# Attention scores from two float32r parts, two heads per product, in three shared two-bank PSUM units

**Profile.** How to read it: one execution, slowest core, us unless ns; L and a number is a source line. 1 busy time by engine, 2 the same in 40 slices (tenths; PEclk the granted TensorE clock), 3 DMA queues, 4 the chain that set the end, 5 groups by cost and what they waited for, 6 DMA issues and landing times. The chain is left out here.

```text
span 2582.1 us, 45077 instructions
## 1 busy us (share of the span) xinstructions
PE 2427.4 (94%) x13088; PEld 982.8 (38%) x13088; DVE 1676.8 (65%) x3382; ACT 1400.1 (54%) x2950; POOL 423.0 (16%) x836
## 2 busy tenths in 40 slices
PE   7995599999999999999999999999999899999999
PEld 4552133333333333333333333333333255656566
DVE  5775588888878888788888788888887011111111
ACT  4441066676766766666676676767767721111110
POOL 5550411010111101011110111101111140303000
PEclk9996599999999999999999999999999999999999
DMA  6999902240413405043140422404000121222210
GB/s 213 295 292 222 140 22 35 44 72 7 73 26 54 71 6 74 10 68 50 30 74 5 73 29 51 72 6 73 6 8 9 43 93 66 82 65 65 65 65 32
DMA packets 135325, 179.78 MB, mean 70 GB/s; under 512 B 14450, under 2 KB 115204, under 8 KB 133060
## 3 DMA queue, kind: packets, MB, share of 16 engines
q1 hardware_dynamic: 132356, 171.91, 31.0%
q0 software_dynamic: 1248, 4.28, 0.5%
q10 hardware_dynamic: 1504, 0.92, 0.1%
HBM read 108.77 MB, written 68.16 MB: 69 GB/s over the span
## 5 line engine op out<-in xcount | busy, mean ns | idle before, releaser
L710 ACT ACTIVATE pr<-sc 128x512 f32<-128x512 f32 (+3 forms) x2560 | 1175.2, 538 | 606.5 <-PE sc L750 602.5
L822 DVE CUSTOM_DVE_ANT_0 ring<-ring,mask 128x640 f32<-128x640 f32 (+7 forms) x1024 | 901.4, 908 | 143.9 <-PE ring L732 129.0
L732 PE MATMUL ring<-ks,qs 96*128 96x512 bf16 (+3 forms) x2752 | 722.9, 347 | 62.5 <-DVE mx L822 25.6
L750 PE MATMUL sc<-qs,ks 99*128 99x512 bf16 (+3 forms) x2560 | 735.2, 354 | 31.3 <-ACT pr L710 13.3
L766 PE MATMUL pv<-pr,vq 128*32 128x512 f32 (+3 forms) x5120 | 604.7, 545 | 14.0 <-POOL pr L683 14.0
L820 DVE TENSOR_REDUCE mx<-ring 128x1 f32<-128x896 f32 (+4 forms) x512 | 489.2, 956 | 122.5 <-PE ring L732 114.6
L683 POOL TENSOR_SCALAR_AFFINE_SELECT pr<-pr 128x256 f32<-128x256 f32 x512 | 209.0, 408 | 1525.2 <-ACT pr L710 1520.3
L750 PEld LDWEIGHTS sc<-qs,ks 99*128 99x128 bf16 x2560 | 212.6, 98 | 586.1 <-ACT pr L710 436.5
L732 PEld LDWEIGHTS ring<-ks,qs 96*128 96x128 bf16 x2752 | 224.4, 99 | 465.3 <-DVE mx L822 185.0
L1031 DVE TENSOR_TENSOR y<-ps_y,x_res 128x256 f32<-128x256 f32 x64 | 27.2, 425 | 440.7 <-PE ps_y L986 440.7
L948 ACT ACTIVATE g<-ps_h,b1c 128x512 f32<-128x512 f32 x128 | 88.0, 687 | 391.4 <-PE ps_h L965 391.4
(11 more groups left out here) (64 smaller groups left out, 857.3 us busy)
## 6 DMA issues: line engine op xcount, KB each, us to landing
qk_scr<-parts SPq DMA_DIRECT2D x64, 384.0 KB, 4.8
qs<-qk_scr SPq DMA_DIRECT2D x96, 256.0 KB, 8.8
ks<-qk_scr SPq DMA_DIRECT2D x96, 256.0 KB, 19.1
v_scr<-vp SPq DMA_DIRECT2D x64, 256.0 KB, 4.6
vq<-v_scr SPq DMA_DIRECT2D x16, 1024.0 KB, 25.5
x_in<-in_x SPq DMA_DIRECT2D x16, 512.0 KB, 4.9
xnT_scr<-xnT SPq DMA_DIRECT2D x16, 512.0 KB, 2.8
zn_scr<-zn SPq DMA_DIRECT2D x64, 128.0 KB, 1.8
```

Source lines behind the costliest of these rows:

```text
L710: nc.scalar.activation(pr[h // 2][s % 2][:, h % 2, q0:], sc[bank(u, s, h)][:, q0:], ACT.Exp).then_inc(exp_done, 1)
L732: ins = pe.matmul(pair[:, at + k1:at + k1 + w], qs[of][0:KROWS, h, t * P:(t + 1) * P], ks[of][0:KROWS, h, k0 + k1:k0 + k1 + w], start=True ...
L750: pe.matmul(sc[bank(u, s, h)][:, q0:], ks[u][:, h, j * P:(j + 1) * P], qs[u][:, h, c * CH + q0:(c + 1) * CH], start=True, stop=True).then_ ...
L822: ins = nc.vector.tensor_tensor_reduce(out=piece, in0=piece, in1=mask[:, MW - keys:MW], scale=1.0, scalar=NEG, op0=ALU.add, op1=ALU.max, a ...
```

**Timings so far.**

| what | before |
|---|---|
| time, median of 3 runs | 2579.87 us (2579.51 to 2581.54) |
| span of the profiled execution | 2582.1 us |
| TensorE (PE) busy | 2427.4 us, 94% |
| VectorE (DVE) busy | 1676.8 us, 65% |
| ScalarE (ACT) busy | 1400.1 us, 54% |
| attention: from the first score product to the last head output | about 299 to 2055 us |
| DMA, mean over the span | 70 GB/s |

**Computes.**

```python
# B, S, D, H, DH = 4, 2048, 256, 16, 16; all float32
xn = layernorm(x)
Q, K, V = (xn @ W + b split into 16 heads of 16, for each of the three)
scores = einsum('bhqd,bhkd->bhqk', Q, K) / sqrt(16)
scores = where(causal, scores, -100000.0)
A = softmax(scores, axis=-1)
Z = einsum('bhqk,bhkd->bhqd', A, V)
attn = einsum('bhsd,de->bse', Z, WO) + 16 * bO
# ffn: 256 -> 1024 -> 256 with gelu; each batch has its own low-rank addition to both weights
y = x + attn + ffn(xn)
```

**Modification.** Q and K are kept as two float32r parts, and a score is a product over 48 rows (three products of parts) and 2 rows of the maximum. Two heads lie in one operand, on partitions 0 to 49 and 64 to 113, and their products are issued one behind the other to the two banks of a unit. Three such units serve both the scores and the maxima, in the order of TensorE's jobs; one exponential reads both banks, as does one maximum (a "whole" job). The causal mask of the maxima is no longer added by VectorE: in the "diagonal" jobs TensorE first writes it as a bf16 product of the identity with the mask. Transposes go to a bank of their own (`turned`). The loop over groups is unrolled. The transfers of Q and K move as many bytes into SBUF as before in longer pieces, and the stores of the first stage 512 KB each in place of 384 KB.

```diff
-PARTS = 3
-TERMS = [(0, 0), (0, 1), (1, 0), (1, 1), (0, 2), (2, 0)]
+PARTS = 2
+PAIRS = GH // 2
+TERMS = [(0, 0), (0, 1), (1, 0)]
 KROWS = len(TERMS) * DH
 KMAX = KROWS + PARTS
...
-        parts = sb("parts", [P, 2, 4, PARTS, CH], BF16)
-        rest = sb("rest", [P, 4, CH])
+        parts = sb("parts", [P, 2, 4, PARTS, CH], F32R)
...
-                            if late(m, 1):
-                                dve.wait_ge(low_ready, 4 * m - 3 + k)
-                            nc.vector.tensor_tensor(rest[:, k], qk32[:, u, k], parts[:, u, k, 0], ALU.subtract).then_inc(rest_ready, 1)
-                            dve.wait_ge(mid_ready, 4 * m + k)
-                            nc.vector.tensor_tensor(parts[:, u, k - 1, 2], rest[:, k - 1], parts[:, u, k - 1, 1], ALU.subtract).then_inc(low_ready, 1)
+                        dve.wait_ge(const_ready, 6)
+                    for k in range(4):
+                        dve.wait_ge(hi_ready, 4 * m + k + 1)
+                        nc.vector.tensor_tensor(parts[:, u, k, 1], qk32[:, u, k], parts[:, u, k, 0], ALU.subtract).then_inc(low_ready, 1)
...
+UNITS = 3
...
+def maxima(c):
+    for p in range(PAIRS):
+        yield ("diagonal", c, p, 0, 0)
+        yield ("odd", c, p, 0, 0)
+        if c == 0:
+            yield ("even", c, p, 0, 2)
+        if c > 1:
+            yield ("even", c, p, 0, 1)
+        for i in range(TT):
+            for k in range(c):
+                yield ("whole", c, p, i, k)
+FIRST_SET = [job for c in range(CB - 1) for job in maxima(c)]
-USES = NM + 2 + CB
-assert USES % RING == 0
...
-def ring_jobs(has_prev, has_next):
+def side_jobs(n):
-    if has_prev:
-        jobs[Z_LAG].append(("z", CB - 1, True))
+    if n > 0:
+        jobs[Z_LAG].append(("z", n - 1, CB - 1))
     for c in range(CB - 1):
-        jobs[FIRST[c + 1] + Z_LAG].append(("z", c, False))
...
+    cycle = [("max", n, job) for job in SECOND_SET[LEAD if n > 0 else 0:]] + [("negate", n, 1)]
+    cycle += second[:TURN_LAG] + [("turn", n + 1, 0)] + second[TURN_LAG:]
-    cycle = maxima_cycle(has_prev)
-    passed, given, spent = 0, 0, 0
+    passed, given = 0, 0
         passed += w
-        while given < len(cycle) and (spent + cost[given] / 2) * sum(room) <= passed * sum(cost):
-            if has_next or not cycle[given][2]:
+        while given < len(cycle) and (given + 0.5) * sum(room) <= passed * len(cycle):
+            if cycle[given][1] < QUADS:
                 jobs[s].append(cycle[given])
-            spent += cost[given]
             given += 1
     return jobs
...
+def tensor_order():
+    order = [("max", 0, job) for job in FIRST_SET] + [("negate", 0, 0), ("turn", 0, 0)]
+    for n in range(QUADS):
+        for s, jobs in enumerate(side_jobs(n)):
+            if n or s:
+                value = [("value", n, s - 1) if s else ("value", n - 1, NS - 1)]
+            else:
+                value = []
+            order += [("score", n, s, 0)] + jobs[0::3] + [("score", n, s, 1)] + jobs[1::3] + value + jobs[2::3]
+    return order + [("value", QUADS - 1, NS - 1), ("z", QUADS - 1, CB - 1)]
+ORDER = tensor_order()
...
 def load_qk(sp, qk_scr, n, buffers):
     qs, ks, loaded = buffers
     for w, dst in ((0, qs), (1, ks)):
-        rows = qk_scr[w].rearrange("s b (g h d) t -> s (b g) d h t", g=QB, d=DH)
-        for i, term in enumerate(TERMS):
-            sp.dma_start(dst[DH * i:DH * (i + 1), :, :], rows[term[w], n]).then_inc(loaded, 16)
+        rows = qk_scr[w].rearrange("s b (g p e d) t -> s (b g) e d p t", g=QB, p=PAIRS, d=DH)
+        for e in range(2):
+            for i, term in enumerate(TERMS):
+                at = HALF * e + DH * i
...
-        qs = [qs0] + [sb(f"qs{u}", [KMAX, GH, S], BF16) for u in range(1, 3)]
-        ks = [ks0] + [sb(f"ks{u}", [KMAX, GH, S], BF16) for u in range(1, 3)]
         zn = [sb(f"zn{v}", [P, TT, GH, DH]) for v in range(2)]
-        sc = [ctx.enter_context(nc.psum_tensor(f"sc{k}", [P, CH], F32)) for k in range(3)]
-        ring = [ctx.enter_context(nc.psum_tensor(f"ring{k}", [P, MW], F32)) for k in range(RING)]
+        unit = [ctx.enter_context(nc.psum_tensor(f"unit{k}", [P, 2, CH], F32)) for k in range(UNITS)]
         pv = ctx.enter_context(nc.psum_tensor("pv", [P, CH], F32))
...
+                            nc.scalar.activation(pr[p][s % 2][:, :, q0:], unit[k][:, :, q0:], ACT.Exp).then_inc(exp_done, 1)
-                            z_out(n - 1, CB - 1, True)
+                        if s == 0 and n > 0:
+                            z_out(n - 1, CB - 1)
+                z_out(QUADS - 1, CB - 1)
...
+                def free_unit(job):
+                    k = IN_UNITS[job]
+                    if k >= UNITS:
+                        before = UNIT_JOBS[k - UNITS]
+                        if before[0] == "score":
+                            pe.wait_ge(exp_done, SCORE[before] + 1)
+                        else:
+                            pe.wait_ge(max_done, MAXIMUM[before] + 1)
+                    return unit[k % UNITS]
+                def score(n, s, p):
...
-                    if s > 0 or h > 2 or not (isinstance(n, int) and n == 0):
-                        pe.wait_ge(exp_done, GH * (NS * n + s) + h - 2)
-                    pe.matmul(sc[bank(u, s, h)][:, q0:], ks[u][:, h, j * P:(j + 1) * P], qs[u][:, h, c * CH + q0:(c + 1) * CH],
+                    if s == FIRST[CB - 1] and p == 0:
+                        pe.wait_ge(m_landed, 32 * (2 * n + 2))
+                    to = free_unit(("score", n, s, p))
+                    for e in range(2):
+                        rows = slice(HALF * e, HALF * e + KMAX)
+                        ins = pe.matmul(to[:, e, q0:], ks[u][rows, p, j * P:(j + 1) * P], qs[u][rows, p, c * CH + q0:(c + 1) * CH],
+                                        start=True, stop=True)
+                    ins.then_inc(sc_ready, 1)
+                def products(to, n, e, p, t, k0, keys, **group):
+                    rows = slice(HALF * e, HALF * e + KROWS)
+                    return pe.matmul(to, qs[n % 3][rows, p, t * P:(t + 1) * P], ks[n % 3][rows, p, k0 * P:k0 * P + keys], **group)
+                def maximum(n, job):
+                    kind, c, p, i, k = job
+                    if job == FIRST_SET[0]:
+                        pe.wait_ge(qk_loaded[n % 3], QKD * (n // 3 + 1))
+                    to = free_unit(("max", n, job))
+                    if kind == "diagonal":
+                        for e in range(2):
+                            pe.matmul(to[:, e, :], const["ident16"][:], const["mask16"][:].rearrange("p t k -> p (t k)"), start=True, stop=False)
+                        for t in range(TT):
+                            for e in range(2):
+                                ins = products(to[:, e, t * P:(t + 1) * P], n, e, p, TT * c + t, TT * c + t, P, start=False, stop=t == TT - 1)
+                    if kind == "odd":
+                        for e in range(2):
+                            products(to[:, e, 0:3 * P], n, e, p, TT * c + 3, TT * c, 3 * P, start=True, stop=True)
+                        for e in range(2):
+                            ins = products(to[:, e, 3 * P:], n, e, p, TT * c + 1, TT * c, P, start=True, stop=True)
+                    if kind == "even":
+                        for d in range(k):
+                            for e in range(2):
+                                ins = products(to[:, e, 2 * P * d:2 * P * (d + 1)], n, e, p, TT * (c + d) + 2, TT * (c + d), 2 * P, start=True, stop=True)
+                    if kind == "whole":
+                        for e in range(2):
+                            ins = products(to[:, e, :], n, e, p, TT * c + i, TT * k, CH, start=True, stop=True)
+                    ins.then_inc(max_ready, 1)
...
+                def maximum(n, job):
+                    kind, c, p, i, k = job
+                    which = int(c == CB - 1)
+                    t0, t1 = SETS[which]
+                    of = unit[IN_UNITS["max", n, job] % UNITS]
+                    dve.wait_ge(max_ready, MAXIMUM["max", n, job] + 1)
+                    if kind == "diagonal":
+                        to = mx[:, GH * t0:GH * t1, DIAGONAL].rearrange("q (h t) -> q h t", h=GH)
+                        ins = nc.vector.tensor_reduce(to[:, 2 * p:2 * p + 2, TT * c - t0:TT * (c + 1) - t0],
+                                                      of[:].rearrange("q e (t k) -> q e t k", t=TT), AX.X, ALU.max)
+                    if kind == "odd":
+                        nc.vector.tensor_reduce(rows(which, p, TT * c + 3)[:, :, REST], of[:, :, 0:3 * P], AX.X, ALU.max)
+                        ins = nc.vector.tensor_reduce(rows(which, p, TT * c + 1)[:, :, REST], of[:, :, 3 * P:], AX.X, ALU.max)
+                    if kind == "even":
+                        for d in range(k):
+                            ins = nc.vector.tensor_reduce(rows(which, p, TT * (c + d) + 2)[:, :, REST], of[:, :, 2 * P * d:2 * P * (d + 1)], AX.X, ALU.max)
+                    if kind == "whole":
```

(166 more changed lines are left out.)

264 lines of the change are left out of this document (80 added, 184 removed).

**Outcome.** The kernel now needs 3.7% more time.

The kernel after takes 2699.63 us in the median of 6 executions (2665.03 to 2760.38), the one before 2580.03 us; 2470 us were forecast. The executions after spread by 3.6%, along with the granted clock of TensorE (0.950 on average in the one of 2665 us, 0.905 in the profiled one of 2760 us), so the ratio of 1.037 (95% interval 1.034 to 1.040) is taken from the three at 2665 to 2683 us, and the profile is of a longer one.

What follows compares the result with a forecast made beforehand. TensorE was taken to set attention before; after the change, a chain coupling TensorE, VectorE and ScalarE sets about 103 us a group. 2580 - 105 (15 groups) - 15 (last group) + 10 (projection) = 2470 us, range 2350 to 2590.

Steps and rivals of the forecast that it cites:

- halving TensorE's work would not reach the end in full: Attention: TensorE sheds about 29 us a group less some 4 for the mask, but VectorE, ScalarE and one shared order limit the saving.
- a group takes about 103 us: Attention: a group put at about 103 us from about 110, 15 groups saving 7 us each, some 105 us.
- the sum of the chain: Full attention step: score to exponential 0.43 us, exponential 1.04, maximum reusing its unit 0.25, head outputs 1.0: about 2.75 us.
- Side by side: Attention score products: two heads' products run side by side at the bf16 rate, TensorE shedding about 29 us a group.
- slow case: Attention: float32r products don't overlap or stream at half rate, chain grows 0.4 us a step, about 2700 us; slower given 0.15.
- The last group: End of attention: the last group, which has no maxima, saves 15 us.
- The projection: Stage before attention: DMA at 0.98 busy, stores grow by 8 MB, 0 to 25 us more, say 10.

**Why the prediction was wrong.**

The main cause is the operand type of the score products, float32r (32 bits) in place of bf16. A pair of float32r products costs TensorE about 0.11 us more than a bf16 pair at each of two places in the chain of a step, and it goes with falls of the granted clock that lengthen the groups further. With the operands of these products alone read as bf16, and all else kept, a middle group took 103.2 us instead of 112.4 us at nearly full clock (over all middle groups 103.7 instead of 119.8 us), and the kernel 2514 us, 0.975 of the time before instead of 1.037. The kernel before needs 107.9 us for such a group.

The profiled execution is 177 us longer than the one before where 110 us less were forecast. Of these 287 us, the 14 middle groups make 161 at nearly full clock and 86 more by the further falls of the clock, group 0 makes 43 and the last group 8, and the projection gives 11 back.

- **That halving TensorE's work would not reach the end in full: right.** Scores and maxima share three units in one fixed order, and a full step is a chain: score, exponential, the maximum that reuses the unit, the head outputs behind it. The timeline after shows such a step of 0.54 + 1.08 + 0.43 + 1.00 = 3.05 us, in groups in which TensorE is busy 84%, VectorE 77% and ScalarE 63%. With half of the exponentials left out, on an engine idle for 37% of the time, the group took 104.1 us with the same float32r products.
- **That a group takes about 103 us: right for bf16, wrong for float32r.** With bf16 in place of float32r in memory and at the products, the pairs kept, a group took 102.6 us, and its steps of all 512 queries 2.73 us on average. The step of the prediction that failed is the sum of the chain, 0.43 us from score to exponential and 0.25 for the maximum's products, 2.75 us in all: float32r products were priced from bf16 rows of the kernel before. With float32r these two terms measured 0.54 and 0.43 us, with bf16 0.43 and 0.32 (so 0.25 was low even for bf16), and the whole step 3.05 us. The weight load was 187 ns against 93, and TensorE's busy time in a group 94.8 us against 84.1. The forecast saved 7 us a group; at nearly full clock (0.98) it was a loss of 4.5 us, over 14 middle groups 63 us, of which the fall of the clock that each such group still has makes about 1.3 us a group.
- **Side by side: right.** Two heads' products on separate partitions took 0.22 us from one pair's start to the next in bf16; with both heads on the same partitions it was 0.44 us, and the group 119.7 instead of 102.6 us. The Trainium skill, page TensorEngine Tiling (Array Packing), section Performance Considerations, gives two-fold row tiling for up to 64 rows of contraction; the 0.22 us agree. The forecast's slow case (float32r products that don't overlap, or stream at half rate, for about 2700 us) named the right operand type and the wrong reason: float32r pairs overlapped too, 0.24 us behind one another where nothing was waited for (pairs that start at 1005.54 and 1005.78 us); it is the first pair after a wait or after head outputs that costs more. That its 2700 us meets the median of 2699.63 is luck: a wide step grew by some 0.2 us against bf16, not by 0.4, and group 0 and the clock made up the rest.
- **The clock: missing from the sum.** It was taken as full, as before (0.96 to 1.00 in the middle groups). With float32r pairs groups ran at 0.71 to 0.98: 119.5 us at 0.90, 130.7 us at 0.80, 141.5 us at 0.71. In the profiled execution the middle groups exceed 112.4 us by 7.4 us on average, 104 us in all, where the kernel before loses 1.2 us a group; in the executions of 2665 to 2683 us it must be far less, since 36 + 63 - 7 - 1.5 = 91 us already make most of the 95 us. The share of busy time in the profile alone doesn't tell which clock was granted. With each product alone on the same 50 rows, TensorE was busy 95% of a stretch of 216 us at half clock; with bf16 pairs it was busy 82% of a group at full clock, and in the kernel before, with 96 to 99 rows, 98% at full clock. The same float32r pairs held the clock at 1.00 when the group was shortened to 104.1 us by half of the exponentials left out. The Trainium skill, page TensorE: Matmul & The Clock Gate, section "What's actually happening", says that the gate follows how busy the engine has been recently; if the profile's busy time is meant, the run with 50 rows disagrees, 204.6 of 215.6 us busy at 0.50. Which property of the products counts was not isolated, and so it stays open why the clock fell.
- **Group 0: missing from the sum.** It grew from 133.5 to 169.8 us. The masks of GpSimd came at 341 us instead of 319, since its small load was issued 6 us later (295.29 against 289.64 us) and kept GpSimd waiting 21 us instead of 4. TensorE waited 38 us for them instead of 14; with the loads issued earlier the wait fell to 8 us and the group to 142.4 us.
- **The last group: sign right, size off.** Forecast 15 us saved, measured 7.1 (91.1 to 84.0), and 11.1 with the products read as bf16 from float32r storage (80.0).
- **The projection: harmless.** Forecast 10 us more for 8 MB more stores at full DMA; attention began 1.5 us earlier (4 us later in another execution). The same stretch that moved 282 GB/s before moves 326 GB/s, in longer pieces. With bf16 in memory, half the bytes for Q and K, it began 39 us earlier, so bytes do count there.

**What to carry to other kernels.**

When an engine at 98% is given half of its work, add up the chain through the buffers it shares with its readers before counting on the saving; here, even with the cheap bf16 operands, TensorE was busy 21 us less in a group (105.6 to 84.3 us) and the group was only 5 us shorter (107.9 to 102.6). Take the price of a product from rows of its own operand type, and the price of the first one after a wait, weight load included, not the spacing in the middle of a row of them. And where small shared loads or masks stand before the first step, see what was moved in front of them.

**What the runs showed of the hardware.**

- float32r weight loads of 128 columns and 50 rows take 187 ns, bf16 ones 93 ns. The Trainium skill, page TensorE: Matmul & The Clock Gate, section "Weight-path perf modes", states that the fast weight load is off for FP32 inputs and brings nothing there; the two numbers agree with float32r being loaded the slow way, which no run here shows more directly.
- A bf16 product read with a step of two elements, the upper halves of 32-bit words, costs nearly what a dense one does: 0.24 and 0.22 us from pair to pair, groups of 103.2 and 102.6 us, TensorE busy 84.1 and 84.3 us.
- The clock of TensorE can stay at half for 216 us of nearly unbroken products (204.6 us busy), when each uses 50 of the 128 rows alone; with two such products side by side it was full (1.00) in 11 of 14 middle groups and 0.97 to 0.98 in the others.
- The clock's falls repeat from group to group in one execution (five groups in a row of 112.3 to 112.7 us at 0.98, three of 119.4 to 119.5 us at 0.90) and differ between executions of the same program: 2665 to 2760 us at mean clocks of 0.950 to 0.905.
